# Early expert loads, earlier group norms and identity products between attention and experts

### What is the reference?

```python
x = x + tanh(g_xattn[3]) * L3_xattn(layernorm(x), ctx_1024, ctx_1024, mask, ...)

def L3_ffn(x, gate_w, gate_b, w1, w2):        # x is layernorm(x): (64, 128, 256)
    logits = einsum('bsd,ed->bse', x, gate_w) + gate_b
    probs  = softmax(logits, axis=-2)                       # over the tokens
    vals, idx = top_k(probs, 8) for every sample and expert
    merged = einsum('bked,bke->bed', x[idx], vals)          # one row for each sample and expert
    h = gelu(einsum('bei,eih->beh', [merged, 1], w1))       # 257 -> 1024
    o = einsum('bej,ejo->beo', [h, 1], w2)                  # 1025 -> 256
    return zeros_like(x).at[idx].add(o * vals)
x = x + tanh(g_ffn[3]) * L3_ffn(layernorm(x), ...)
```

### What does the change do?

It lets the loads of two slots (`weights_mid`, `after_slot`) start when the last attention's value products are done, for which `after_slot` moves in the layout. The norms of the groups are taken a half group earlier. The second group is turned, and copied out of PSUM, in halves. Identity products whose result nobody reads are issued before the second half's transposes and before the last products. ScalarE's order in the routing changes, with one Gelu on a single column in it.

```diff
-        groups_slot, lg, pe_, o_all, after_slot, top, sm, merged, o_part = scope(
+        MERGED_N, AFTER_AT = KT * (NE * NB + CT - NB), TURNED_AT + 2 * KT * GROUP * P + 5 * D + 96 + H * (HD + 1) + 4 * P
+        rest = AFTER_AT - (TURNED_AT + NB * D + 12 + MERGED_N + PARTS_KEPT * D)
+        groups_slot, lg, pe_, o_all, top, sm, merged, o_part, _, after_slot = scope(
...
@@ attention_dve
-                if b == NB and st + 1 in GROUPED:
+                if b == NB and a == 1:
                     group_apply(dve, st + 1, 0, 0, 1)
+                if b == NB and a == 3:
+                    group_apply(dve, st + 1, 1, 1, 0)
...
                     if b == NB - 2:
                         group_norm(dve, 7, 0, 0, 0)
+                        group_stats(dve, 7, 0, 1)
                     if b == NB - 1:
-                        group_stats(dve, 7, 0, 1)
+                        group_apply(dve, 7, 0, 0, 1)
+                        group_stats(dve, 7, 1, 0)
@@ groups
+        def half_bank(st, g, j, k):
+            return (3 if (st, g, j // 2) == (7, 1, 1) else 5) + k
+
         def group_transpose(pe, st, g, s):
             done = NG * (st // 4)
-            pe.wait_ge(S["xn_ready"], at(st, 0) + GROUP * (g + 1))
             wait(pe, S["gxT_ready"], 2 * (done + g))
...
             for j in range(GROUP):
+                if (st, g, j) == (7, 1, 2):
+                    keep_clock(pe, 7, 10)
+                pe.wait_ge(S["xn_ready"], at(st, 0) + GROUP * g + j + 1)
                 for k in range(KT):
-                    last = pe.transpose(ps[:, 5 + k, j * P:(j + 1) * P], gx[:, s, j, k * P:(k + 1) * P], ident[:, :])
+                    last = pe.transpose(ps[:, half_bank(st, g, j, k), j * P:(j + 1) * P], gx[:, s, j, k * P:(k + 1) * P],
+                                        ident[:, :])
                 last.then_inc(S["xT_done"], 1)
+
+        def keep_clock(pe, bank, n):
+            for i in range(n):
+                pe.matmul(ps[:, bank, D:D + P], ident, ident, start=True, stop=True)
+        def half_copy(act, st, g, s, half):
+            act.wait_ge(S["xT_done"], at(st, 0) + GROUP * g + 2 * half + 2)
+            cols = slice(half * 2 * P, (half + 1) * 2 * P)
+            for k in range(KT):
+                ins = act.copy(gxT[:, s, k, cols], ps[:, half_bank(st, g, 2 * half, k), cols])
+                if half:
+                    ins.then_inc(S["gxT_ready"], 1)
@@ choose_act, step
-                    act.wait_ge(S["l3_step"], 6 * g + 1)
-                    act.activation(pe_[:, s, :], lg[:, s, :], ACT.Exp, bias=sm[:, 0:1], accum_out=sm[:, 1:2])\
-                       .then_inc(S["l3_e"], 1)
+                if g >= 0 and group_exists(g + 1):
+                    half_copy(act, 7, g + 1, 1 - s, 0)
                 if group_exists(g - 1):
                     act.wait_ge(S["mT_done"], g)
                     wait(act, S["mg_done"], g - 2)
                     act.copy(mT[:, 1 - s, :], ps[:, 1, 0:P]).then_inc(S["mT_ready"], 1)
+                if group_exists(g):
+                    act.wait_ge(S["l3_step"], 6 * g + 1)
+                    act.activation(pe_[:, s, :], lg[:, s, :], ACT.Exp, bias=sm[:, 0:1], accum_out=sm[:, 1:2])\
+                       .then_inc(S["l3_e"], 1)
+                if g >= 0 and group_exists(g + 1):
+                    half_copy(act, 7, g + 1, 1 - s, 1)
+                if g == NG - 1:
+                    act.activation(act_s[:, 3:4], act_s[:, 0:1], ACT.Gelu)
...
-                if g >= 0 and group_exists(g + 1):
-                    group_copy(act, 7, g + 1, 1 - s, S["lg_done"], g)
@@ choose_dve
                 then(dve.tensor_reduce(sm[:, 0:1], lg[:, s, :], AX.X, ALU.max, negate=True))
+                if g == 0:
+                    group_apply(dve, 7, 1, 1, 1)
...
                 if g < 0:
-                    group_norm(dve, 7, 1, 1, 0)
+                    group_stats(dve, 7, 1, 1)
                 if g == 0:
-                    group_norm(dve, 7, 1, 1, 1)
@@ load_expert
-            elif e >= len(slots) - 3:
-                sp.wait_ge(S["x_added"], at(7, 0))
+            elif e == len(slots) - 2:
+                sp.wait_ge(S["v_done"], 4 * NB)
+                sp.wait_ge(S["five_added"], NB)
+            elif e == len(slots) - 3:
+                sp.wait_ge(S["v_done"], 4 * NB)
@@ experts_pe, behind the last expert
+            keep_clock(pe, 0, 12)
             pe.wait_ge(mk_moved, 16 * TILES * GROUP)
```

More of the change, by code:

```diff
@@ L212, in flamingo_program @@
                                 ("gxT", [P, 2, KT, GROUP * P]), ("hid", [P, FT, GROUP * P]))
-        groups_slot, lg, pe_, o_all, after_slot, top, sm, merged, o_part = scope(
+        MERGED_N, AFTER_AT = KT * (NE * NB + CT - NB), TURNED_AT + 2 * KT * GROUP * P + 5 * D + 96 + H * (HD + 1) + 4 * P
+        rest = AFTER_AT - (TURNED_AT + NB * D + 12 + MERGED_N + PARTS_KEPT * D)
+        groups_slot, lg, pe_, o_all, top, sm, merged, o_part, _, after_slot = scope(
             ("groups_slot", [P, EXPERT]), ("lg", [P, 2, P]), ("pe_", [P, 2, P]), ("o_all", [P, NB, D]),
-            ("after_slot", [P, EXPERT]), ("top", [P, 8]), ("sm", [P, 4]),
-            ("merged", [P, KT, NE * NB + CT - NB]), ("o_part", [P, PARTS_KEPT, D]))
+            ("top", [P, 8]), ("sm", [P, 4]), ("merged", [P, KT, NE * NB + CT - NB]), ("o_part", [P, PARTS_KEPT, D]),
+            ("after_part", [P, rest]), ("after_slot", [P, EXPERT]))
         assert EXPERT + 4 * P == TURNED_AT and EXPERT >= GROUPS_N
@@ L1940, in step @@
                     act.copy(mT[:, 1 - s, :], ps[:, 1, 0:P]).then_inc(S["mT_ready"], 1)
+                if group_exists(g):
[6 more added lines that the diff above has]
+                    act.activation(act_s[:, 3:4], act_s[:, 0:1], ACT.Gelu)
+                if group_exists(g - 1):
                     act.wait_ge(S["mg_done"], g)
```

### Where does the old version spend its time?

How to read it: one execution, slowest core, us unless ns; L and a number is a source line. 1 busy time by engine, 2 the same in 40 slices (tenths; PEclk the granted TensorE clock), 3 DMA queues, 4 the chain that set the end, 5 groups by cost and what they waited for, 6 DMA issues and landing times.

```text
span 744.6 us, 16175 instructions; the slowest of 8 cores (734.1 to 744.6 us)
## 1 busy us (share of the span) xinstructions
PE 622.5 (84%) x6506; PEld 451.0 (61%) x6506; DVE 399.3 (54%) x941; ACT 277.1 (37%) x521; POOL 244.8 (33%) x347
## 2 busy tenths in 40 slices
PE   6999896898988999899988888989975996656655
PEld 5777774687865758777777667777754432222223
DVE  2778883587875212677676846877664231010112
ACT  1545543245444232454554323664631321111110
POOL 2165447313864312343443323221013431121112
PEclk9999998599999999999999989999995897576579
DMA  7980000000030000000000009600006899999991
GB/s 215 281 307 7 1 2 0 1 2 1 1 114 1 0 1 1 1 2 2 3 2 3 3 4 317 246 1 3 1 2 236 267 324 347 348 347 347 345 341 65
DMA packets 12074, 83.66 MB, mean 112 GB/s; under 512 B 3392, under 2 KB 4800, under 8 KB 7360
## 3 DMA queue, kind: packets, MB, share of 16 engines
q1 hardware_dynamic: 8128, 80.65, 32.1%
q0 software_dynamic: 2560, 1.06, 0.6%
q10 hardware_dynamic: 1312, 0.92, 0.5%
HBM read 79.99 MB, written 1.05 MB: 109 GB/s over the span
## 4 chain that ended last, share of the span: by engine, by line
PE 50%; DMA 17%; DVE 13%; issue 11%; ACT 5%; POOL 4%; ACTq 0%; DVEq 0%; POOLq 0%
DMA weights_early<-in_experts 10%; DMA expert_slot<-in_experts 6%; PE ps L1305 4%; PE ps L866 4%; PE ps L938 4%; PE ps L1842 4%; PE ps L1831 4%; PE ps L930 4%; DVE nm L1146 3%; PE ps L979 2%; PE ps L1251 2%; DVE probs L1151 2%; ACT wide L1450 2%; PE ps L2063 2%; PE ps L2044 2%
## 5 line engine op out<-in xcount | busy, mean ns | idle before, releaser
L2145 DVE COPY o_part<-ps 128x256 f32<-128x256 f32 x32 | 13.6, 425 | 115.9 <-PE ps L2063 109.8
L2012 POOL DMA_DIRECT2D o_all<-o_part x64 | 32.1, 506 | 120.7 <-DVE o_part L2145 120.5
L1146 DVE TENSOR_REDUCE nm<-ps 128x8 f32<-128x1024 f32 x48 | 58.5, 1219 | 18.4 <-PE ps L930 18.2
L930 PEld LDWEIGHTS ps<-kT,qm 32*128 32x128 f32 x768 | 48.6, 193 | 21.6 <-issue 21.6
L1151 DVE TENSOR_TENSOR probs<-ps,nm 128x1024 f32<-128x1024 f32 x48 | 58.8, 1224 | 1.7
L930 PE MATMUL ps<-kT,qm 32*128 32x128 f32 x768 | 57.9, 290 | 0.0
L300 POOL TENSOR_TENSOR veps<-mv,const 128x1 f32<-128x1 f32 x48 | 11.0, 229 | 141.8 <-DVE mv L295 134.5
L938 PE MATMUL ps<-const,probs 128*128 128x128 f32 x384 | 53.5, 286 | 3.5 <-ACT probs L1055 3.4
L1055 ACT ACTIVATE probs<-probs 128x1024 f32<-128x1024 f32 x48 | 49.7, 1056 | 14.0 <-DVE probs L1151 14.0
L938 PEld LDWEIGHTS ps<-const,probs 128*128 128x128 f32 x384 | 46.1, 148 | 7.3 <-ACT probs L1055 5.9
L1108 ACT COPY probs<-ps 128x1024 f32<-128x1024 f32 x48 | 48.0, 1027 | 6.4 <-PE ps L938 6.0
(11 more groups left out here) (272 smaller groups left out, 1424.3 us busy)
## 6 DMA issues: line engine op xcount, KB each, us to landing
weights_early<-in_experts SPq DMA_DIRECT2D x12, 2048.0 KB, 27.8
expert_slot<-in_experts SPq DMA_DIRECT2D x8, 2048.0 KB, 41.7
wide<-in_experts SPq DMA_DIRECT2D x3, 2048.0 KB, 32.8
weights_mid<-in_experts SPq DMA_DIRECT2D x3, 2048.0 KB, 36.2
after_slot<-in_experts SPq DMA_DIRECT2D x3, 2048.0 KB, 40.5
groups_slot<-in_experts SPq DMA_DIRECT2D x3, 2048.0 KB, 42.3
weights_early<-in_weights SPq DMA_DIRECT2D x1, 2377.5 KB, 28.5
weights_early<-in_weights SPq DMA_DIRECT2D x1, 2180.0 KB, 17.6
```

The lines of the kernel that those rows point to most:

```text
L930: last = pe.matmul(ps[:, g, j * P:(j + 1) * P], qm[rows, s, j % 2, j // 2, :], kT[rows, s, j // 2 % KEY_TILES[a], :], start=False, stop=Tr ...
L1146: dve.tensor_reduce(most, scores, AX.X, ALU.max).then_inc(S["max_done"], 1)
L2012: eng.dma_start(o_all[CT * t + e:CT * t + e + 1, :, :], o_part[CT * t:CT * t + NB, i:i + 1, :])\
```

### What were the times without the change?

| | before |
|---|---|
| time, median of 3 (lowest to highest) | 748.11 us (746.86 to 752.49) |
| profiled execution: its time | 746.44 us |
| profiled execution: span of its slowest core | 744.6 us |
| spans of the 8 cores | 734.1 to 744.6 us |
| busy share PE, DVE, ACT, POOL | 84%, 54%, 37%, 33% |
| DMA moved, mean rate | 83.66 MB, 112 GB/s |

### What was predicted before the run?

After the last attention the kernel waits on the routing, then streams experts with DMA engines full, so an earlier stream moves the end equally. Terms 2.8 + 1.0 + 0.8 + 1.5 + 0.7 = 6.8 us gave 741.3 us, range 736 to 747.

### What happened to the run time?

The edit saved 0.69% of the run time.

| | before | after |
|---|---|---|
| time, median of 14 (lowest of 14) | 748.14 us (744.15) | 742.21 us (740.33) |
| ratio, 95% interval | | 0.9931 [0.9914, 0.9948] |
| profiled execution: time, span of the slowest core | 746.44, 744.6 us | 741.97, 738.7 us |
| spans of the 8 cores | 734.1 to 744.6 us | 726.6 to 738.7 us |

The kernel became faster by 0.7%: 5.9 us by the medians, 5.2 by the ratio (0.0069 x 748).

A forecast was written before the change was run, and what follows sets the result against it.

The forecast's parts named there:

- main step: Behind the last attention: the expert stream opens when the tenth slot comes free, after an 18.9 us wait for the last merge.
- The two early loads: Two loads moved into the last attention: they already ran inside the 18.9 us wait, so moving them brings nothing by itself.
- Norms a half step ahead: Group norm before the routing: one of its two halves leaves the path, 2.8 us.
- Halves and order in the routing: Routing: half of eight transposes done before, 1.0 of 1.98 us; first routing and its copy for the merge go earlier, 0.8 us.
- The first filling: Ten identity products in the routing's wait: may keep 2.4 GHz, up to 1.8 us on each of two merges, counted 1.5 us.
- The way to slower that was forecast: Both sets of identity products run at 1.2 GHz and delay what follows, merges stay slow: about 750 us; slower by over 1%, 0.05.
- The last filling: Twelve identity products in the wait before the last products at the end: those products, 5.13 us, gain perhaps 0.7 us.
- The early Gelu: In the routing: it lies beside the tenth slot's load and was counted as nothing.

### Why was the prediction right, and which of its terms were off?

The prediction was 741.3 us (736 to 747), and 742.21 us was measured. Its main step was that the weights' stream sets the end, and that it opens when the last merge frees the slot over the normalised groups. That held, and it is the main cause of the gain: on the mean of the eight cores that release came 13.2 us behind the attention's last residual instead of 19.75, 6.6 us sooner. This stretch, up to the issue of the load into that slot, is called the routing here. The second cause is the finish, from the last expert's copy out of PSUM to the end of the span, which became 1.7 us shorter. Two kernels that only lengthen the path to the release show that it is passed on: fifty identity products instead of ten made the routing 8.9 us longer and the mean of the eight cores' spans, over all executions, 8.7 us; the half step of norms put back made the routing 3.7 us longer and the mean span 3.8 us. By the ratios the time grew by 6.7 and 2.5 us.

**The two early loads bring nothing.** Forecast so, and shown: with them put back behind the attention the kernel took 742.89 us, a ratio to the kernel before of 0.9931, just that of the whole change. They run in a stretch in which the queue has nothing else that it may load.

**Norms a half step ahead: right. Halves and order in the routing: underrated.** Forecast were 2.8 us for the norms and 1.0 + 0.8 us for halved transposes and order. The last norm came 2.8 us behind the attention's last residual instead of 5.5, on every core: 2.7 us. With the half step put back the routing was 3.7 us longer, and the excess is an overrun of the identity products that then start late. Without any identity products the routing was 5.6 us shorter than before; less the norms, 2.9 us are left for the halves and the order, against the 1.8 that were forecast. The forecast counted the halved transposes, but not that the copies out of PSUM behind them are halved as well (0.65 instead of 1.08 us). Halves and order were not run by themselves.

**The first filling, ten identity products ahead of the second half's transposes, was overrated.** Forecast 1.5 us, by letting both merges gain. Without both fillings the routing was 1.0 us longer, and of the two only the first lies in the routing. Only the first merge gained (1.97 to 2.32 us over the cores instead of 3.62); the second ran at 1.2 GHz in nearly its whole length, on every core of every kernel (3.23 to 3.63 us, granted clock 0.50 to 0.57). Part of what the first saved was then spent waiting for the second choice on VectorE. The way to slower that was forecast, fillings at 1.2 GHz that hold back what follows, did not come: on all cores the ten products took 2.40 us and the twelve 2.94 us, at a granted clock of 1.00.

**The last filling, twelve identity products ahead of the last products, was underrated by a factor of two to three.** Forecast 0.7 us, from a row that showed the last products at 5.13 us. That row was one of the shortest of the eight: 5.08 to 6.69 us over the cores, 5.8 on the mean, and 3.69 on all of them with the filling. The finish was 1.7 us shorter in the change. Added alone to the kernel before, the twelve products shortened the finish by 2.1 us and the time by 2.5, a ratio of 0.9969 [0.9938, 0.9999]; they fit into a wait of 3.6 us that was there anyway.

**The sum came out right by two errors that cancel, so its closeness is partly luck.** The shortenings add up to 8.3 us (6.6 + 1.7), more than the 6.8 forecast. The other error is that the sum let the time move as the path does. The mean of the eight spans nearly did: it fell by 7.9 us, from 741.5 (43 executions) to 733.6 (14), with a standard error of 0.3. But the time is that of the slowest core, and this core lay 6.4 us above the mean of the eight in the changed kernel, 4.7 before (standard errors 0.3 each). So the time moved by 5.9 us by the medians, 5.2 by the ratio. Why the cores lie further apart was not tried and stays open.

In the profiled executions the stream of the experts, between routing and finish, took 1.2 us more than before (155.54 against 154.33). That is not shown to be a cost of the change: over all the kernels that were run the stream lay between 154.0 and 155.5 us, in no order with the start of it, with one profile each, and in the mean spans only 0.4 us of the 8.3 are missing. The early Gelu was counted as nothing. Its table load of 1.28 us does stand ahead of the merge's end now, and the first reload after the tenth slot came 6.2 us behind it instead of 7.0; the stream became no shorter in the profiles, and it was not tried by itself.

The Trainium skill, in "TensorE: Matmul & The Clock Gate", section "What's actually happening", says that the array's clock is throttled by default and that activity releases it, with 1.2 and 2.4 GHz as its two levels. The trace agrees on the levels: the granted clock was 0.50 or 1.00, apart from stretches that hold a change, and the same merge took 3.62 or 1.97 us. The Trainium skill, in "HBM Reference", section "Specifications (TRN2)", gives about 358 GB/s as a core's share while both cores of a pair stream. The trace agrees, with 334 to 353 GB/s in the stretches of 10 us from 610 to 700 us, of the slowest core before and after, in which the DMA engines were full.

### What carries over to other kernels?

When a stream of loads sets the end, look for the buffer that is freed last ahead of it and shorten the work up to that release; moving loads that already fit into the wait changes nothing. Filling an idle wait of TensorE with idle products pays where the products behind it are on the path, less what it overruns the wait: forty products too many made the routing 8.9 us longer. Take a term that depends on the clock from all cores, not from one core's row. Where the time is that of the slowest core, read the mean of all cores over many executions beside it: here the one fell by 5 to 6 us and the other by 8.

### What did the runs show of the hardware that was not expected?

Long dense work did not protect the products behind it. With fifty identity products TensorE was busy for 11.3 us on end at full clock, and some 5 us after its end the clock fell all the same. Stretches of that kernel's core 1, as above:

```profile
572.00:574.00 2.00, 1.87 (x17) 1.63 (x16) 0.00 (x0) 0.10 (x1) 0.00 (x0) 1.00 0.03 8
574.00:576.00 2.00, 0.99 (x18) 0.60 (x18) 0.24 (x1) 1.07 (x4) 0.00 (x0) 1.00 0.00 0
576.00:578.00 2.00, 1.91 (x16) 1.80 (x16) 1.22 (x9) 1.89 (x4) 0.00 (x0) 1.00 0.00 0
578.00:580.00 2.00, 1.18 (x5) 0.89 (x5) 0.27 (x2) 0.68 (x4) 0.86 (x1) 0.56 0.00 0
580.00:582.00 2.00, 2.00 (x11) 2.00 (x11) 0.00 (x0) 0.00 (x0) 1.99 (x5) 0.50 0.21 49
```

Between the filling and the fall TensorE stood idle three times for longer than 0.3 us: 0.74, 0.41 and 0.55 us. No single long wait lies there, and the clock was lost between the two merges all the same. What it takes to hold it was not tried. On every core of every kernel the second merge was 1.3 to 1.7 us longer than the 1.97 us that the first took at full clock.
